# Embedding sums of ten tables: another order of tables, the last tiles by halves of the batch, and x in a ring of longer loads

**Profiler page.** One profiled execution on the slowest core, in us unless ns is written; L12 is line 12 of the kernel. 1 busy time (PEld: TensorE's weight loads), 2 busy tenths in 40 slices (PEclk: granted clock), 3 DMA queues, 4 the chain that ended last, 5 costly groups with the idle time before them and its releaser, 6 DMA issues.

```text
span 283.9 us, 2928 instructions
## 1 busy us (share of the span) xinstructions
PE 218.4 (77%) x878; PEld 154.2 (54%) x878; DVE 240.3 (85%) x236; ACT 227.6 (80%) x271; POOL 88.1 (31%) x68
## 2 busy tenths in 40 slices
PE   0459989998887878888687778778778778777791
PEld 0338657776565655555465555555555555545561
DVE  3752999999999989988789988988988988888874
ACT  0769999999978878878887877877877878778762
POOL 0432427317234124107244044044044044004000
PEclk9998999999999999999999999999999999999997
DMA  7999999999999999999999999999999999999972
GB/s 234 396 404 415 407 417 415 420 413 418 416 422 418 419 423 413 419 417 420 413 421 415 420 421 417 421 423 414 418 422 419 416 418 415 418 413 420 410 304 99
DMA packets 22417, 113.88 MB, mean 401 GB/s; under 512 B 3728, under 2 KB 4752, under 8 KB 10752
## 3 DMA queue, kind: packets, MB, share of 16 engines
q1 hardware_dynamic: 16976, 106.90, 91.5%
q10 hardware_dynamic: 5424, 6.79, 6.7%
HBM read 110.79 MB, written 2.88 MB: 400 GB/s over the span
## 4 chain that ended last, share of the span: by engine, by line
DMA 63%; issue 23%; DVE 6%; ACT 3%; PE 2%; POOL 1%; ACTq 1%; DVEq 0%; POOLq 0%
DMA x_ring<-in_x_dram 58%; DVE is_one L450 5%; DMA whole<-in_w_dram 5%; ACT is_set L296 2%; PE sums L385 1%; ACT turned L307 1%; POOL low L366 1%; PE sums L392 1%; DVE total L487 0%; ACT whole L289 0%; ACTq L276 0%; POOL high L364 0%; DVE results L490 0%; DVE results L493 0%; ACTq L283 0%
## 5 line engine op out<-in xcount | busy, mean ns | idle before, releaser
L450 DVE TENSOR_SCALAR_CACHE_REDUCE is_one<-x_ring 128x2048 uint8<-128x2048 f32 (+2 forms) x108 | 226.2, 2114 | 29.0 <-DMA x_ring<-in_x_dram 28.8
L296 ACT ACTIVATE is_set<-x_ring 128x2048 fp32r<-128x2048 uint32 (+2 forms) x108 | 192.2, 1784 | 37.2 <-DMA x_ring<-in_x_dram 37.1
L385 PE MATMUL sums<-is_set,low 128*128 128x512 f32 x398 | 134.8, 420 | 59.6 <-ACT is_set L296 52.7
L385 PE MATMUL sums<-is_set,high 128*128 128x512 f32 x398 | 125.9, 398 | 0.0
L385 PEld LDWEIGHTS sums<-is_set,low 128*128 128x128 f32 x398 | 68.4, 191 | 104.2 <-ACT is_set L296 54.3
L385 PEld LDWEIGHTS sums<-is_set,high 128*128 128x128 f32 x398 | 75.9, 191 | 17.5
L364 POOL CAST high<-whole 128x1024 fp32r<-128x1024 f32 (+5 forms) x31 | 27.0, 871 | 170.5 <-ACT whole L289 170.5
L366 POOL TENSOR_TENSOR low<-whole,high 128x1024 fp32r<-128x1024 f32 (+5 forms) x31 | 60.6, 1953 | 2.5
L296 ACT ACTIVATION_READ_ACCUMULATOR is_set<-x_ring 128x1 f32 (+1 forms) x108 | 20.7, 192 | 0.0
L289 ACT ACTIVATE whole<-whole 128x512 f32<-128x512 f32 (+5 forms) x31 | 16.8, 541 | 4.1 <-DMA whole<-in_w_dram 4.1
L392 PE MATMUL sums<-identity,turned 128*128 128x128 f32 x80 | 11.2, 286 | 0.8 <-ACT turned L337 0.8
(11 more groups left out here) (17 smaller groups left out, 3.7 us busy)
## 6 DMA issues: line engine op xcount, KB each, us to landing
x_ring<-in_x_dram SPq DMA_DIRECT2D x91, 1024.0 KB, 18.3
x_ring<-in_x_dram SPq DMA_DIRECT2D x16, 512.0 KB, 10.2
whole<-in_w_dram ACTq DMA_DIRECT2D x19, 256.0 KB, 7.5
out_dram<-results SPq DMA_DIRECT2D x10, 256.0 KB, 12.4
x_ring<-in_x_dram SPq DMA_DIRECT2D x1, 448.0 KB, 6.5
whole<-in_w_dram ACTq DMA_DIRECT2D x2, 192.0 KB, 5.7
whole<-in_w_dram ACTq DMA_DIRECT2D x2, 160.0 KB, 7.2
out_dram<-results ACTq DMA_DIRECT2D x1, 256.0 KB, 2.1
```

Of the source, the lines that this page charges most:

```text
L296: nc.scalar.activation(is_set[chunk.k % SETS][0:chunk.rows, 0:chunk.n * BATCH], x_of(chunk).bitcast(U32), ACT.Sign, accum_out=set_counts[0 ...
L385: last = nc.tensor.matmul(sums[:, summing(n, half), :], w, x[0:chunk.rows, at:at + HALF], start=first, stop=False, skip_group_check=True)
L450: nc.vector.tensor_scalar(is_one[chunk.k % 2][0:chunk.rows, 0:chunk.n * BATCH], x_of(chunk), 1.0, None, ALU.is_equal, ALU.add, accum_out=o ...
```

**Old kernel.**

| | before |
|---|---|
| median of 3 runs | 285.73 us (285.54 to 285.94) |
| profiled execution, its own time | 285.67 us |
| span of that execution in the trace | 283.9 us |
| busy: VectorE, ScalarE, TensorE, GpSimd | 240.3, 227.6, 218.4, 88.1 us |
| moved by DMA | 113.88 MB, mean 401 GB/s |
| VectorE count of one tile, of two tiles | 1.22 and 2.29 us, 0.08 us to read the count out |
| ScalarE signs of one tile, of two tiles | 1.04 and 1.91 us, 0.19 us to read the count out |
| GpSimd, one difference of 1024 elements | 2.39 us |
| ScalarE copy of 512 elements from PSUM, of 256 | 0.60 and 0.38 us |
| VectorE add of 512 elements from PSUM, each combining step of 512 | 0.69 and 0.69 us |
| four transposes of 128 columns | 0.65 us |
| store of 256 KB at the end, issue and landing | 0.37 and 2.1 us |

**Task.**

```python
VOCABS = [12500, 6250, 2500, 1250, 625, 250, 1000, 500, 200, 100]
...
embs = [jnp.dot(x, w) for x, w in zip(xs, ws)]
emb_sum = embs[0]
q_emb = jnp.dot(xs[0] ** 2, ws[0] ** 2)
for i in range(1, len(xs)):
    emb_sum = emb_sum + embs[i]
    q_emb = q_emb + jnp.dot(xs[i] ** 2, ws[i] ** 2)
fm_ans = 0.5 * (emb_sum ** 2 - q_emb)
return jnp.concatenate([fm_ans] + embs, axis=-1)
```

**Change tried.** Table 2 (20 tiles) now stands last and table 6 moves ahead of table 0. In table 2's last groups nearly all chunks have one tile, and its last two tiles are loaded and multiplied by halves of the batch: first 512 of the batch for both tiles, then the other 512. x has a ring of 20 tiles, with loads of up to four tiles (two chunks of ScalarE and TensorE) and one count by VectorE for each; in table 2 a load has one chunk, and a count at most two tiles. The running total is kept unturned and added by GpSimd from the copies that ScalarE makes; of a table's sums only the product half is turned, by transposes of 64 columns. At the end VectorE adds the last table's sums to the total straight from PSUM, half by half, TensorE turns the total once, ScalarE squares its sum half and VectorE subtracts the other; the first output is stored in two halves. The last x is counted in two pieces around these steps, and the counts are reduced in parts that TensorE adds up.

```diff
+H = "halves"
 FULL = [2, 2, 2, 2]
 ORDER = [
     (8, [[1, 1]]),
@@ -32,23 +34,26 @@
     (4, [[2, 2, 1]]),
     (7, [[2, 1, 1]]),
     (3, [[2, 2, 2], [2, 1, 1]]),
-    (2, [FULL, [2, 2, 2], [2, 2, 1, 1]]),
     (1, [FULL] * 6 + [[1]]),
+    (6, [[2, 2, 2, 1, 1]]),
     (0, [FULL] * 12 + [[1, 1]]),
-    (6, [[2, 2, 2, 1, 1]]),
+    (2, [FULL, [2, 1, 1, 1, 1], [1, 1, 1, 1, H]]),
 ]
 LAST = ORDER[-1][0]
 CHUNK = max(FULL)
 GROUP = sum(FULL)
-SLOTS = 8
+LOAD = 4
+RING = 20
+LANDS = 16
+
 SETS = 5
 WHOLES = 3
 PAIRS = 4
 AHEAD = 3
-COPY_AFTER, TURN_AFTER, ADD_AFTER = 2, 3, 5
+COPY_AFTER, TURN_AFTER, TAKE_AFTER = 1, 2, 4
...
+def plan_counts():
+
+    lists = []
+    for group in GROUPS:
+        joined = []
+        for chunk in group.chunks:
+            most = 2 if group.table == LAST else LOAD
+            if joined and (chunk.tail and group.table != LAST or len(chunk.halves) == 1
+                           or sum(c.n for c in joined) + chunk.n > most):
+                lists.append(joined)
+                joined = []
+            joined.append(chunk)
+        lists.append(joined)
+    loads, counts, at = [], [], 0
+    for chunks in lists:
+        one = chunks[0]
+        if len(one.halves) == 1:
+
+            parts = [(one.tile + i, 1) for i in range(2)]
+        elif one.table == LAST:
+            parts = [(chunk.tile, chunk.n) for chunk in chunks]
+        else:
+            parts = [(one.tile, sum(chunk.n for chunk in chunks))]
+        length = sum(n for _, n in parts) * one.width
+
+        at = 0 if at + length > RING * BATCH else at
+        own = []
+        for tile, n in parts:
+            own.append(Load(len(loads) + len(own), one.table, tile, n, one.first, one.width, one.rows, at))
+            at += own[-1].length
+        counts.append(Count(len(counts), own, chunks))
+        place = own[0].at
+        for chunk in chunks:
+
+            chunk.place, place = place, place + chunk.n * chunk.width
+            chunk.load = max((load for load in own if load.at < place), key=lambda load: load.at)
+        for load in own:
+            load.count = counts[-1]
+        loads += own
+    for load in loads:
+
+        had = [other.count for other in loads[:load.i] if other.land == load.land or
+               other.at < load.at + load.length and load.at < other.at + other.length]
+        load.free = max([count.c + 1 for count in had] + [0])
+    return loads, counts
+
+
+LOADS, COUNTS = plan_counts()
+NCOUNTS = len(COUNTS)
...
-            for chunk in CHUNKS:
-                if chunk.k >= SLOTS:
-
-                    sp.wait_ge(ones_counted, chunk.k - SLOTS + 1)
-                    sp.wait_ge(set_counted, chunk.k - SLOTS + 1)
-                at = chunk.tile * BATCH
-                sp.dma_start(x_of(chunk),
-                             x_end[chunk.table] if chunk.tail else
-                             x_dram[chunk.table][:, at:at + chunk.n * BATCH]
-                             ).then_inc(x_landed[chunk.slot], 16)
+            free = 0
+            for load in LOADS:
+                if load.free > free:
+
+                    free = load.free
+                    sp.wait_ge(ones_counted, free)
+                    sp.wait_ge(set_counted, COUNTS[free - 1].chunks[-1].k + 1)
+                at = load.tile * BATCH + load.first
+                sp.dma_start(in_ring(load.at, load.length)[0:load.rows],
+                             x_end[load.table][:, load.first:load.first + load.width] if load.tail else
+                             x_dram[load.table][:, at:at + load.length]
+                             ).then_inc(x_landed[load.land], 16)
...
-            sp.wait_ge(fm_ready, 1)
-            sp.dma_start(out[0], results[:, 0, :, :]).then_inc(stored, 16)
+            for half, blocks in enumerate(halves):
+                sp.wait_ge(fm_ready, half + 1)
+                sp.dma_start(out[0][:, blocks, :], results[:, 0, blocks, :]).then_inc(stored, 16)
...
             def count_set(chunk):
-                act.wait_ge(x_landed[chunk.slot], 16 * (chunk.turn + 1))
+                for load in chunk.count.loads:
+                    if load.i <= chunk.load.i and (load is chunk.load or len(chunk.halves) == 1):
+                        act.wait_ge(x_landed[load.land], 16 * (load.turn + 1))
                 if chunk.k >= SETS:
                     act.wait_ge(x_multiplied, chunk.k - SETS + 1)
+                length = chunk.n * chunk.width
                 nc.scalar.activation(
-                    is_set[chunk.k % SETS][0:chunk.rows, 0:chunk.n * BATCH],
-                    x_of(chunk).bitcast(U32), ACT.Sign,
+                    is_set[chunk.k % SETS][0:chunk.rows, 0:length],
+                    in_ring(chunk.place, length)[0:chunk.rows].bitcast(U32), ACT.Sign,
                     accum_out=set_counts[0:chunk.rows, chunk.k:chunk.k + 1]).then_inc(set_counted, 1)
             def copy_sums(n):
@@ -303,18 +403,19 @@
                 if n >= 2:
                     act.wait_ge(sums_turned, n - 1)
...
                         copy_emb(n, ORDER[n][0])
             n = NT - 1
-            act.wait_ge(x_multiplied, END[n])
-            act.wait_ge(sums_turned, n - 1)
-            for half in range(2):
+            act.wait_ge(sums_turned, n)
+            for half, blocks in enumerate(halves):
+
+                act.wait_ge(added, n + half + 1)
                 nc.scalar.activation(turned[n % 2][:, half * HALF:(half + 1) * HALF],
                                      sums[:, summing(n, half), :], ACT.Copy).then_inc(sums_copied, 1)
-            for half, blocks in enumerate(halves):
-
-                act.wait_ge(added, n + half + 1)
-                nc.scalar.activation(results[:, LAST + 1, blocks, :], turning(n)[:, blocks, 0, :],
-                                     ACT.Copy).then_inc(emb_copied, 1)
-            act.wait_ge(emb_copied, NT + 1)
+                act.wait_ge(total_turned, half + 1)
+                nc.scalar.activation(half_squared[:, blocks, :], turned_total[:, blocks, 0, :], ACT.Square,
+                                     scale=0.5).then_inc(squared_sum, 1)
+            act.wait_ge(sums_turned, NT)
+            nc.scalar.activation(results[:, LAST + 1, :, :], turning(n), ACT.Copy).then_inc(emb_copied, 1)
+            act.wait_ge(emb_copied, NT)
             act.dma_start(out[LAST + 1], results[:, LAST + 1, :, :]).then_inc(stored, 16)
...
+            def weigh():
+                pool.wait_ge(added, NT - 1)
+                nc.gpsimd.tensor_scalar(total[:, :], total[:, :], weight[:, 0:1], None, ALU.mult
+                                        ).then_inc(total_weighted, 1)
+
+
+            adds_after = {}
+            for n in range(NT - 1):
+                ready = min(END[n] - 1 + COPY_AFTER, NCHUNKS - 1)
+                at = min(CHUNKS[ready].group.g + AHEAD - 1, NGROUPS - 1)
+                adds_after[at] = adds_after.get(at, []) + [n]
...
+                for n in adds_after.get(g, []):
+                    pool.wait_ge(sums_copied, n + 1)
+                    if n:
+                        pool.wait_ge(added, n)
+                        nc.gpsimd.tensor_tensor(total[:, :], total[:, :], turned[n % 2][:, :], ALU.add
+                                                ).then_inc(added, 1)
+                    else:
+                        nc.gpsimd.tensor_copy(total[:, :], turned[n % 2][:, :]).then_inc(added, 1)
+            weigh()
...
-                        for half in range(2):
-                            at = t * BATCH + half * HALF
+                        for half in chunk.halves:
+                            at = t * chunk.width + half * HALF - chunk.first
                             last = nc.tensor.matmul(sums[:, summing(n, half), :], w,
                                                     x[0:chunk.rows, at:at + HALF], start=first,
                                                     stop=False, skip_group_check=True)
@@ -389,11 +511,11 @@
             def turn(n, blocks):
                 for b in range(blocks.start, blocks.stop):
-                    last = nc.tensor.transpose(turning(n)[:, b, :, :],
-                                               turned[n % 2][:, b * P:(b + 1) * P], identity[:, :])
-                last.then_inc(sums_turned, 1)
-
-            pe.wait_ge(constants, 4)
+                    last = nc.tensor.transpose(turning(n)[:, b, :], turned[n % 2][0:D, b * P:(b + 1) * P],
+                                               identity[0:D, 0:D])
+                return last
+
+            pe.wait_ge(constants, 8)
             pe.wait_ge(unit_ready, 1)
             for group in GROUPS:
                 pe.wait_ge(parts_ready, group.g + 1)
@@ -404,18 +526,33 @@
                         if n >= 2:
                             pe.wait_ge(emb_copied, n - 1)
-                            pe.wait_ge(added, n - 1)
-                        turn(n, slice(0, NB))
+                        turn(n, slice(0, NB)).then_inc(sums_turned, 1)
             n = NT - 1
```

(185 more changed lines are left out.)

54 lines of the change are left out of this document (34 added, 20 removed).

**Forecast.** Transfers were taken to bind the steady stage, leaving mainly the tail to save: 3.7 us there plus 0.7 us of transfers, 285.7 - 4.4 = 281.3 us. Range 279.3 to 283.6 us.

**Outcome.** Faster: a run takes 2.5% less time than it did.

| | before | changed |
|---|---|---|
| median | 285.84 us (285.54 to 286.51, 4 runs) | 278.65 us (278.50 to 278.81, 4 runs) |
| ratio to before | | 0.9745, 95% interval 0.9727 to 0.9764 |
| span in the trace | 283.9 us | 276.7 us |
| busy: VectorE, ScalarE, TensorE, GpSimd | 240.3, 227.6, 218.4, 88.1 us | 225.0, 225.4, 215.7, 110.9 us |
| DMA | 113.88 MB, mean 401 GB/s | 113.85 MB, mean 412 GB/s |

The changed kernel is 7.2 us faster, beyond the lower end of the forecast range (279.3 us).

A forecast was written before the change was run, and what follows sets the result against it.

The forecast's parts named there:

- The bound: Steady stage, 80 to 230 us: 16 DMA engines always busy at 419 GB/s, VectorE and ScalarE with 12% and 18% to spare.
- 0.7 us for the longer pieces: Transfer-bound stage: loads of four tiles make packets twice as long, allowed 0.7 us as a judgement, not from a row.
- The tail, forecast at 3.7 us: Behind the last x: only half a batch of two tiles remains after the last load, so 11.8 us falls by 3.7 us.
- the last x land at 272.1 us: Kernel before: VectorE waits for a chunk until 269.68 us, two more tiles follow at the same pace, landing about 272.1 us.
- 8.1 us were forecast: Tail after the change: 7.8 us from conversion to landing and hand-overs, with 0.3 us for ScalarE possibly behind.
- the 0.3 us by which ScalarE might be behind: Eight one-tile chunks: ScalarE needs 1.23 us each, a tile arrives every 1.25 us, which may leave it 0.3 us behind.
- 2.11 us of matmuls: Tail of the kernel before: read as one tile's matmuls, followed by 0.87 us of turning table 0.
- the last 1.86 us: Tail of the kernel before: read as the last tile's matmuls, after the turning of table 0.
- 1.1 us for half the batch of two tiles: Tail after the change: half the matmuls, 1.1 us, a term of the 7.8 us.
- table 0's turning in TensorE's queue: Tail of the kernel before: turning table 0, 0.87 us, stands in TensorE's queue before the last tile.
- The strongest case against: Ring places free only after four-tile counts; stream gaps or ScalarE lagging lose 5 us more than gained, 287 us; slower: 0.05.
- The fear that ScalarE falls behind over the one-tile chunks: Table 2's end: part of the case for 287 us, as an alternative to gaps in the stream; chance of slower 0.05.

**Why the direction was right and the size too small.**

**What the change did, in one account.** The kernel went from 285.84 to 278.65 us. Between two fifths and a half of it is the pace of the transfers: with loads of four tiles a partition's piece is 16 KB long instead of 8 KB, the steady rate rose from 419 to 424 GB/s, and x was in 3 us earlier. Two runs show this from both ends. The changed kernel with loads of two tiles and all else as it is took 281.70 us, 3.05 us more than 278.65, at 418 GB/s (3.6 us by the ratios to the kernel before); and the kernel before with loads of four tiles as its main change (with ten slots instead of eight, and the last table loaded chunk by chunk) took 282.56 us against 285.71 us, 3.15 us less, at 425 GB/s. The rest, 3.64 us (285.34 us before against the 281.70 us of the changed kernel with short loads), lies nearly all in the tail, from the landing of the last x to the end, which fell from 11.8 to 8.3 us in the traces, and there mainly in the order of the tables.

**The bound was named rightly.** The forecast said that the transfers bind the steady stage, since the DMA engines are busy all the time while VectorE and ScalarE have 12% and 18% to spare. So it is: VectorE lost 15 us of work (240.3 to 225.0 us busy) and GpSimd gained 23 us (88.1 to 110.9), and the transfers came in earlier by the same 3 us where loads were lengthened with VectorE's work untouched.

**The failed step: 0.7 us for the longer pieces.** The forecast allowed this as a judgement and no row stood behind it; it measured 3.05 us undone and 3.15 us done alone. That the engines are always busy and the bytes the same was taken to leave little to save, and this was the error: a busy DMA engine also spends time on each packet. The queue of x had 16976 packets and was busy for 259.8 us before, 11936 packets and 256.5 us after; the cleanest pair, the changed kernel with long and with short loads, has 4.2 us for 6048 packets over 16 engines, 11 ns each. The records of single packets show the same: a packet of 8 KB took 314.5 ns and one of 16 KB 617.2 ns, so that two short ones take 11.8 ns more than a long one. Even the trace before had the price, as packets of 4 KB took 162.6 ns in it (mean of 128 between 80 and 230 us) and those of 8 KB 314.5 ns: two of 4 KB take 10.7 ns more than one of 8 KB. With 11 ns the count from the diff alone would have done: 39 loads of four tiles spare 128 packets each, about 5000 in all, 312 for each engine, 3.4 us.

**The tail, forecast at 3.7 us, was right in size, with small misses that nearly cancel.** The forecast let the last x land at 272.1 us, and the trace has it at 272.15 us: the old tail was 11.8 us. In the changed kernel the last x lands at 268.33 us and the tail is 8.3 us where 8.1 us were forecast, so that it fell by 3.5 us. The terms are near the sum's (conversion 1.06 and 0.18, half the matmuls 1.23, add 0.75, copy 0.60, square 0.38, copy of the results 0.60, issue 0.37, landing 2.3 us), and the last store has landed at 275.89 us, 7.6 us after the last x. The 0.8 us from there to the end of the span had no term in the sum, and the 0.3 us by which ScalarE might be behind did not come: it starts 0.07 us after the landing. The forecast also read 2.11 us of matmuls as those of one tile and the last 1.86 us as those of the last tile; each is eight matmuls, and a tile takes four, so each is two tiles. Its 1.1 us for half the batch of two tiles is not hurt by that.

**The landing came 3.8 us earlier, and 3.0 us of that is the length of the loads.** With short loads in the changed kernel the last x lands at 271.36 us. The other 0.8 us, from 272.15 to 271.36 us, were not traced to a cause; the spans of the kernel before alone lie between 283.5 and 284.2 us.

**What in the tail did it.** The forecast named table 0's turning in TensorE's queue. The runs show the order of tables as the largest part: with the last two tiles by halves and chunks of two tiles in both cases, putting table 6 last instead of table 2 took the kernel from 279.17 to 281.50 us, 2.3 us, and the tail from 9.3 to 11.5 us. It is not the turning alone (0.64 us there). Table 6 has 8 tiles, so table 0's copy of 1.0 us, its result copy of 0.6 us and its transposes fall between the last conversions and matmuls, and ScalarE takes the last x 2.3 us after its landing; table 2 has 20, and they are done with long before. Chunks of one tile instead of two are worth 0.5 us by the medians (279.17 against 278.65 us) and 1.0 us by the tails (9.3 and 8.3 us). What remains, the halves, the totals on GpSimd and the split store together, took the tail only from 11.8 to 11.5 us under the old order. Yet in the changed kernel the last two tiles as wholes cost 0.75 us (279.40 us, a tail of 9.1 us): what the halves are worth depends on the order. The tails are those of single executions, and the totals were never undone by themselves, so that what these are worth stays open.

**The feared gaps did not come, and need room not to.** The strongest case against was that places come free only after a count of four tiles, with gaps in the stream and 287 us. In the changed kernel's ring of 20 tiles the rate is 421 GB/s from 20 to 40 us. The mechanism is real in a smaller space: loads of four tiles in the kernel before with its eight slots (16 tiles) dropped to 240 GB/s from 36 to 38 us, ScalarE waited 2.88 us for four tiles of the last table that landed together, and it took 287.08 us. With ten slots, and the last table's loads kept short, it took 282.56 us. The fear that ScalarE falls behind over the one-tile chunks was not borne out either: the last conversions started every 1.3 us, with 0.1 to 0.2 us of idle time between them.

**What to carry to other kernels.**

When the DMA engines show as always busy, look at packets as well as bytes: packets spared, divided by 16, times the 10 to 12 ns that this case shows, is time, even where pieces are 8 KB already. Here a longer load needed a deeper ring and had to stop before the last pieces (both were changed together), or it gave back in gaps and in a late burst what it gained in rate. And put a table or stage with many tiles last: the closing work of the one before it must be through before the last piece arrives.

**What the runs showed of the hardware.**

Long packets bring a little even when no engine of DMA is ever idle: 418 GB/s with 8 KB and 424 GB/s with 16 KB a packet in the same kernel. This core streamed alone. The Trainium skill, "HBM Reference", section "Specifications (TRN2)", puts a lone core's rate at about 425 GB/s, bounded by its 16 DMA engines, and the traces agree with 424 to 425.

TensorE's clock fell early in the changed kernel, without a cost that shows in the transfers. Its windows:

```profile
16.00:18.00 2.00, 0.00 (x0) 0.00 (x0) 2.00 (x1) 0.89 (x2) 0.36 (x1) 0.87 1.12 447
18.00:28.00 10.00, 8.37 (x30) 6.00 (x31) 7.88 (x8) 8.91 (x13) 7.10 (x6) 0.50 1.00 416
```

TensorE was idle from 16 to 18 us, the clock fell towards the end of that stretch (0.87 in the mean), and from 18 us on the granted clock was 0.50, the 1.2 GHz level, until it rose between 30 and 32 us; over 20 to 40 us it was 0.72 where it had been 0.91 before. The transfers went on at 421 GB/s in that stretch. In the kernel before with long loads and ten slots the clock stayed at 1.00 in the same stretch, and its transfers had the same pace, 422 GB/s.
